# Who multiplies the first expert's rows and adds the tokens' own rows in the combine-and-scan stage

### What does this kernel compute?

```python
# end of layer 0: two experts of each token, weighted by their gates, and the token's own row
y_ord = y[e_ord, jnp.minimum(pos, C - 1)] * within[:, None].astype(y.dtype)
y_tk = y_ord.reshape(K, T, D).transpose(1, 0, 2)
cw = topw * within.reshape(K, T).T.astype(topw.dtype)
out = jnp.einsum('tk,tkd->td', cw, y_tk)
...
x = x + _L0_ffn_ref(_L0_cond_ref(...), ...)       # x1

# start of layer 1: the scan
conv = conv_b + sum((x_pad[:, k:k + L, :] * conv_w[k, 0] for k in range(K)))
proj = conv @ Wp + bp
B_t = jax.nn.softplus(proj[..., :N])
C_t = jnp.tanh(proj[..., N:])
u = x @ Ws + bs
...
state = decay * state + dt * b_t * u_t            # y_t = c_t * state
return y @ Wo + bo
```

### Which lines change?

For the pairs from n = 2 on, `half` is made in two operations. ScalarE multiplies `yk[0][j]` by the gate and writes `half[j]` (`scaled_rows`), and GpSimd adds `xr` to it in place (`halves`). VectorE makes only `whole`. `scaled_rows(n)` stands on ScalarE ahead of `body` of pair n - 2, so behind `out` of pair n - 3. `halves(n)` stands on GpSimd ahead of the gathers of pair n + 1. The pairs 0 and 1 are made as before. The arithmetic is the same but for rounding.

```diff
--- before.py
+++ after.py
@@ -881,6 +881,7 @@
     x_rows = [sem(f"x_rows{q}") for q in range(2)]
     half_ready, whole_ready, x1_turned, x1_out, x1_split, padded = (sem(n) for n in ("half_ready", "whole_ready", "x1_turned", "x1_out", "x1_split", "padded"))
     loaded = mem["scan_loaded"]
+    scaled = sem("rows_scaled")
     setup, bias_sum, bias_ready = sem("scan_setup"), sem("bias_sum"), sem("bias_ready")
     sp_step = sem("sp_step")
     part, conv_ready, bc_sum, u_sum = sem("part"), sem("conv_ready"), sem("bc_sum"), sem("u_sum")
@@ -932,6 +933,12 @@
             pool.wait_ge(x1_out, XO * (n + 1))
             b = slice(n * PAIR, (n + 1) * PAIR)
             pool.tensor_tensor(x1r[1][:, b, PAD:LP], x1[:, 1, b, PAD:LP], x1r[0][:, b, PAD:LP], ALU.subtract).then_inc(x1_split, 1)
+
+        def halves(n):
+            pool.wait_ge(x_rows[n % 2], 16 * (n // 2 + 1))
+            for j in range(TILES):
+                pool.wait_ge(scaled, TILES * (n - 2) + j + 1)
+                pool.tensor_tensor(half[j][:, :], half[j][:, :], xr[n % 2][:, j, :], ALU.add).then_inc(half_ready, 1)
 
         fetch(0)
         for k in range(KD):
@@ -944,6 +951,8 @@
         rest(0)
         fetch(1)
         for n in range(1, NP_):
+            if n >= 2:
+                halves(n)
             if n + 1 < NP_:
                 fetch(n + 1)
             rest(n)
@@ -968,6 +977,13 @@
                 b = bass.ds(n * PAIR + s, 1)
                 nc.scalar.activation(x1[:, :, b, PAD:LP].rearrange("p k o t -> p k (o t)"), p_x[:, :, :], ACT.Copy).then_inc(x1_out, 1)
                 nc.scalar.activation(x1r[0][:, b, PAD:LP].rearrange("p o t -> p (o t)"), p_x[:, 1, :], ACT.Copy).then_inc(x1_out, 1)
+
+        def scaled_rows(n):
+            for j in range(TILES):
+                act.wait_ge(gathered[j], 32 * n + 32)
+                act.wait_ge(whole_ready, TILES * (n - 1) + j + 1)
+                g = cw[:, n * PAIR + j // 2, 0, j % 2:j % 2 + 1]
+                nc.scalar.activation(half[j][:, :], yk[0][j][:, :], ACT.Copy, scale=g).then_inc(scaled, 1)
 
         def body(i, q):
             n = 2 * i + q
@@ -995,6 +1011,7 @@
         rows_out(1)
         for i in range(NP_ // 2 - 1):
             for q in range(2):
+                scaled_rows(i * 2 + q + 2)
                 body(i, q)
                 rows_out(i * 2 + q + 2)
                 out(i, q)
@@ -1035,11 +1052,12 @@
             return cw[:, bass.ds(n * PAIR + j // 2, 1), k, j % 2]
 
         def combine(n, q):
-            dve.wait_ge(x_rows[q], 16 * (n // 2 + 1) if isinstance(n, int) else n * 8 + 16 - 8 * q)
-            for j in range(TILES):
-                dve.wait_ge(gathered[j], 32 * n + 32)
-                V.scalar_tensor_tensor(half[j][:, :], yk[0][j][:, :], gate(n, j, 0), xr[q][:, j, :], ALU.mult, ALU.add).then_inc(half_ready, 1)
-            if not isinstance(n, int) or n:
+            if n < 2:
+                dve.wait_ge(x_rows[q], 16)
+                for j in range(TILES):
+                    dve.wait_ge(gathered[j], 32 * n + 32)
+                    V.scalar_tensor_tensor(half[j][:, :], yk[0][j][:, :], gate(n, j, 0), xr[q][:, j, :], ALU.mult, ALU.add).then_inc(half_ready, 1)
+            if n:
                 dve.wait_ge(x1_turned, PAIR * n)
             for j in range(TILES):
                 dve.wait_ge(half_ready, TILES * n + j + 1)
```

### What did one profiled run look like?

One profiled execution on the slowest core, in us unless ns is written; L12 is line 12 of the kernel. 1 busy time (PEld: TensorE's weight loads), 2 busy tenths in 40 slices (PEclk: granted clock), 3 DMA queues, 4 the chain that ended last, 5 costly groups with the idle time before them and its releaser, 6 DMA issues.

```text
span 2368.4 us, 56047 instructions
## 1 busy us (share of the span) xinstructions
PE 2115.3 (89%) x22090; PEld 1383.7 (58%) x22090; DVE 1779.3 (75%) x5457; ACT 1090.0 (46%) x3158; POOL 649.4 (27%) x531
## 2 busy tenths in 40 slices
PE   6888888884899999679879999999999999999996
PEld 5777777773788888533345444555454454444552
DVE  5555555556877787579769988889988889888894
ACT  2333333331232223135456655666556566555561
POOL 0000000002333331254233443234442334433340
PEclk9999999999999999799899999999999999999998
DMA  3000000011333333343100000000000000000000
GB/s 150 12 10 12 12 10 12 12 46 34 65 95 102 106 97 88 89 119 98 35 1 1 15 10 13 13 13 1 1 6 1 19 15 19 14 11 19 19 15 18
DMA packets 64036, 84.35 MB, mean 36 GB/s; under 512 B 14564, under 2 KB 52024, under 8 KB 63784
## 3 DMA queue, kind: packets, MB, share of 16 engines
q1 hardware_dynamic: 57256, 63.65, 8.9%
q0 software_dynamic: 6528, 17.25, 2.6%
HBM read 59.38 MB, written 21.50 MB: 34 GB/s over the span
## 4 chain that ended last, share of the span: by engine, by line
PE 37%; DVE 8%; ACT 3%; issue 2%; POOL 1%; DVEq 0%; POOLq 0%
PE bank L1514 10%; PE bank L1487 9%; PE bank L1588 4%; PE bank L1530 4%; PE bank L1564 2%; DVE pr L1819 2%; PE bank L1577 2%; DVE pr L1832 2%; PE bank L1557 1%; PE bank L1543 1%; PE bank L1555 1%; ACT qkT L1730 1%; DVE pr L1831 1%; DVE pT L1837 1%; POOL xn_raw L1423 1%
## 5 line engine op out<-in xcount | busy, mean ns | idle before, releaser
L718 ACT ACTIVATE gelu<-p_h,b 128x360 f32<-128x360 f32 x192 | 107.8, 562 | 271.0 <-PE p_h L653 253.7
L1438 POOL TENSOR_TENSOR qk_rows<-qk_rows,rs 128x512 f32<-128x512 f32 x128 | 162.0, 1271 | 132.6 <-DVE rs L1790 130.5
L1819 DVE CUSTOM_DVE_ANT_0 pr<-bank,mask 128x128 f32<-128x128 f32 (+1 forms) x512 | 158.2, 348 | 49.3 <-PE bank L1557 48.1
L241 ACT ACTIVATE t_f<-p_f 128x32 f32<-128x32 f32 x256 | 50.6, 198 | 267.7 <-PE p_f L169 267.7
L1443 POOL TENSOR_TENSOR qk_rows<-qk_rows,rn 128x512 f32<-128x512 f32 x128 | 162.9, 1306 | 24.0 <-ACT rn L1724 24.0
L804 POOL DMA_INDIRECT rin<-h_rows,tok x72 | 110.2, 1530 | 207.1 <-PE p_t L639 169.3
L506 POOL TENSOR_TENSOR in_sub<-in_sub,slot_consts 128x1152 f16<-128x1152 f16 (+1 forms) x2 | 8.1, 4064 | 558.4 <-DVE in_sub L498 558.4
L304 DVE SCALAR_TENSOR_TENSOR keep<-t_f,cell 128x32 f32<-128x32 f32 x256 | 49.4, 193 | 148.0 <-ACT t_f L241 148.0
L1419 POOL TENSOR_TENSOR xn_raw<-x 128x512 f32<-128x512 f32 x16 | 20.3, 1270 | 510.9 <-DVE x L1859 510.9
L669 PE MATMUL p_y<-w_hi,hid_hi 128*120 128x256 f16 x576 | 157.0, 273 | 0.0
L669 PE MATMUL p_y<-w_hi,hid_lo 128*120 128x256 f16 x576 | 157.0, 273 | 0.0
(11 more groups left out here) (327 smaller groups left out, 6951.4 us busy)
## 6 DMA issues: line engine op xcount, KB each, us to landing
w_raw<-in_L_ffn_W SPq DMA_DIRECT2D x16, 1024.0 KB, 9.6
expert_rows<-yout SPq DMA_DIRECT2D x24, 360.0 KB, 3.2
xt<-in_xT_tb SPq DMA_DIRECT2D x4, 1024.0 KB, 10.3
h_rows<-rows SPq DMA_DIRECT2D x32, 128.0 KB, 1.7
xr<-in_x_rows SPq DMA_DIRECT2D x8, 512.0 KB, 5.9
x_kept<-x SPq DMA_DIRECT2D x16, 256.0 KB, 2.9
x_chunk<-x_kept SPq DMA_DIRECT2D x16, 256.0 KB, 2.8
out_features<-x SPq DMA_DIRECT2D x16, 256.0 KB, 2.1
```

The source lines that it names most:

```text
L718: nc.scalar.activation(gelu[u % 3][:, :], p_h[u % 3][:, :], ACT.Gelu, bias=b1[c // CPE][:, j:j + 1], scale=1.0 / E_SCALE).then_inc(gelu_re ...
L1438: nc.gpsimd.tensor_tensor(t, t, rs[m % 2][:, :], ALU.add).then_inc(added, 1)
L1819: last = V.tensor_tensor_reduce(out=pr[g][b % 3][:, i:j], in0=bank[S_BANKS[g]][:, i:j], in1=mask[:, i:j], scale=-1.0, scalar=3e38, op0=ALU ...
```

### How fast was the old version?

| what | before |
|---|---|
| time, median of 3 runs | 2368.82 us (2367.44 to 2371.41) |
| profiled execution, its own time | 2370.16 us |
| its span in the trace | 2368.4 us |
| VectorE busy over the whole span | 1779.3 us (75%) |
| ScalarE busy | 1090.0 us (46%) |
| GpSimd busy | 649.4 us (27%) |
| TensorE busy | 2115.3 us (89%) |
| from 1060 to 1120 us: VectorE, ScalarE, GpSimd busy | 59.44, 28.19 and 30.83 us of 60 |

### What happened to the run time?

The edit cost 0.57% of the run time.

| | median | range | runs |
|---|---|---|---|
| before | 2368.01 us | 2363.84 to 2371.41 | 6 |
| changed | 2381.86 us | 2378.57 to 2383.68 | 6 |

The ratio is 1.0057, with a 95% interval of 1.0045 to 1.0069: by the medians the changed kernel is 13.85 us slower. The span of its profiled execution is 2380.3 us. VectorE is busy for 1774.8 us instead of 1779.3, ScalarE for 1100.0 instead of 1090.0 and GpSimd for 664.1 instead of 649.4. So the work moved, and the time grew.

A forecast was written before the change was run, and what follows sets the result against it. VectorE was taken to set the pace, with the moved work waiting behind its own product. From 2368.8 us, +12 us for pairs 4 to 7 and -1.6 us for pairs 2 and 3 gave about 2379 us, range 2374 to 2385 us.

The forecast's parts named there:

- Main cause: Steady pairs 4 to 7: ScalarE multiplies only after an output copy waiting on VectorE's product; about 3 us lost per pair, +12 us.
- The length of the chain: Steady pair, from the recurrence product's end to VectorE leaving the combine: about 6.2 us, against 3.1 us before.
- The additions: GpSimd's four 128x256 additions in a steady pair: about 0.6 us each, half of its 128x512 operation.
- The first multiplication: ScalarE's 128x256 multiplication behind the output copy: about 0.38 us, by the copy of that size, entered as 0.4 us.
- The early pairs: Pairs 2 and 3 have slack, by no output copy ahead and by a gather wait: -1.6 us in all.
- The gathers: Gathers start about 3 us later in each pair, but so does their use.
- The way to the other side: Halves ready before VectorE comes to them, as in pair 2: 9.5 us won, 2359.3 us; faster by over 0.2% had chance 0.03.
- The end: After the scan: the delay passes whole to the transformer, which starts when the scan ends.

### Why was the prediction right, and where a step was off?

The kernel was forecast at 2379 us, in a range of 2374 to 2385 us, and took 2381.86 us. The forecast loss was 10.2 us and the measured one 13.85 us.

**Main cause, as forecast.** The multiplications of pair n stand on ScalarE behind the output copy of pair n - 3. That copy waits for TensorE's product of `yy`, the last thing that VectorE makes ahead of the combine. Taking the halves off VectorE thus made VectorE wait for a chain that starts with its own last result. In a steady pair it went on to the convolution 7.06 us behind the product instead of 3.09 us. With the same operations and only ScalarE's order changed, so that the multiplications come ahead of the output copy, the kernel took 2368.2 us against 2367.54 us of before, and four pairs took 71.47 us instead of 87.31 us. That shows the cause: the place and not the amount of work. That it was no faster than before, with 1.58 us of VectorE's work gone from each pair, has other reasons, told below.

**The length of the chain, mis-sized.** From the end of the product to the convolution it was forecast at 6.2 us: 2.66 us until ScalarE is free, 0.4 us for the first multiplication, four additions of 0.6 us, and 0.7 us for hand-overs and the last `whole`. It took 7.06 us: 2.67, 0.64, 3.15 and 0.60 us. The additions were sized most wrongly. The 0.6 us were half of GpSimd's 128x512 operation (1.17 us), but a 128x256 addition took 0.73 us, and 0.91 us where it began while a `whole` ran on VectorE, a collision for which the forecast had no term. The first multiplication was late by 0.24 us: one took 0.50 us and not the 0.38 us of a PSUM copy of its size, and the hand-over to GpSimd came on top. That makes 3.97 us lost in a pair and not 3, or 15.8 us in four pairs and not 12.

**The early pairs, credited with a gain that did not come.** They were forecast at -1.6 us, from slack in both. With the change in pairs 2 and 3 alone the kernel took 2368.11 us against 2367.54 us. The interval of that ratio (0.9991 to 1.001) is some 2 us wide to either side and could hide the 1.6 us, but in the trace the stretch was only 0.26 us shorter. Pair 2 did save its four operations. VectorE then waited 1.30 us for `lz`, since ScalarE had waited for gathers ahead of the nonlinear parts (`zz` began at 1028.94, and at 1020.50 before), and after that 9.84 us for pair 3's additions. These stand behind the row copies of pair 2 and an output copy on ScalarE, and those behind TensorE, which projected without a gap and came to turning pair 2's rows 21.38 us behind the start of pair 1's convolution, against 21.41 us before. The operations saved could not bring this chain forward. The forecast had counted pair 3's wait for a gather as slack and had not looked for the chain that would end last in the gather's place. In the profiled execution of the whole change the stretch took 1.42 us more. There TensorE's first projection ran about 6 us at the low clock, from 1025.71 to 1031.66, against about 3 us before, and it turned the rows 23.06 us behind that start. Both had stood behind a TensorE wait of over 7 us. That the longer time at the low clock belongs to the change isn't shown; with pairs 2 and 3 alone it was about 3 us.

**The gathers.** They were forecast to start later in each pair without holding anything up, and that was so: from 1060 to 1140 us no multiplication of the changed kernel waited for one. There was little to spare: with the multiplications ahead of the output copy, the fourth of a steady pair waited 0.34 to 0.59 us for its gather.

**The way to the other side, mis-sized.** It was put as: halves ready in time, 9.5 us won, 2359.3 us. With the halves in time the kernel took 2368.2 us, and with the first-expert operations of pairs 2 to 7 left out altogether and nothing in their place 2362.03 us. Two things hold the gain back. First, a second loop is as long as VectorE's own: output product on TensorE, output copy, nonlinear parts and row copies on ScalarE, turning and projection on TensorE. It took 17.9 us a pair where VectorE's took 17.87, and it stayed at 17.9 with those operations gone, while VectorE's own pairs fell to 16.3 to 17.1 us. Second, additions on GpSimd beside VectorE's step lengthen that step from 3.47 to 5.09 us, which eats the 1.58 us saved.

**The end.** The delay passed to the transformer but for a little: from pair 6's convolution to the last product the changed kernel took 1.44 us less. Before, GpSimd's conversions for the next stage ran beside `bt` and `d`, which took 1.39 and 1.47 us instead of 0.68 and 0.74, as VectorE's timeline of before shows:

```profile
1134.28 1.39 DVE L1069 SCALAR_TENSOR_TENSOR bt<-zz,lz 64x512 f32<-64x512 f32 x1
1135.70 1.47 DVE L1072 SCALAR_TENSOR_TENSOR d<-bt,sp_v,uu 64x512 f32<-64x512 f32 x1
```

In the changed kernel the conversions fell beside the convolution, whose operations took 0.74 us as always.

### What carries over to other kernels?

An operation moved to an idle engine starts when that engine's program comes to it and not when its inputs are there. So look which wait stands ahead of it in the new order, and whether that wait hangs on the very engine that is to be relieved. Here one place forward in the order was worth the whole 14 us. And before work is taken off the busiest engine, measure the next loop: leave the work out altogether and see what is won, here 5.5 us of 9.5, of which the trace puts only 1.3 us in the steady pairs and behind them.

### What did the runs show of the hardware?

- VectorE and GpSimd slowed each other where both read two SBUF operands. With the additions beside VectorE's step, `d` took 1.10 us instead of 0.74, `yy` 1.03 instead of 0.68, and an addition 1.11 us on average. In the changed kernel an addition took 0.73 us, and 0.91 us where it began while a `whole` ran; that `whole` took 0.86 us instead of 0.47. The convolution, which reads one operand from PSUM, took its usual 0.74 us beside GpSimd's conversions. The Trainium skill, page "SBUF — State Buffer", section "SBUF: two separate sides", says that the two engines hold one pair of ports in turn, for a whole instruction, when VectorE reads two SBUF operands and GpSimd reads SBUF. The traces agree: both streams were lengthened when they met. Rows of the changed kernel, from the timelines of GpSimd and VectorE:

```profile
1090.96 0.73 POOL L941 TENSOR_TENSOR half<-half,xr 128x256 f32<-128x256 f32 x1 [7.20 <-ACT half L986]
1092.33 0.91 POOL L941 TENSOR_TENSOR half<-half,xr 128x256 f32<-128x256 f32 x1
1091.79 0.86 DVE L1064 SCALAR_TENSOR_TENSOR whole<-yk,cw_seq,half 128x256 f32<-128x256 f32 x1 [4.13 <-POOL half L941]
1094.31 0.47 DVE L1064 SCALAR_TENSOR_TENSOR whole<-yk,cw_seq,half 128x256 f32<-128x256 f32 x1
```

- TensorE's granted clock fell to the lower level (1.2 GHz) at some of its waits for ScalarE's row copies, and its 512-column matmuls then started 0.43 us apart instead of 0.22. With the additions left out it waited 2.92 us once, with no fall, and 3.26 to 3.28 us four times, with a fall each time (0.51 from 1074 to 1080 us). In the changed kernel the wait took 2.09 to 2.11 us five times, and the clock fell behind two of them. Before, it took 1.67 to 1.69 us four times, with no fall. A fall costs only what it adds to the longest chain: the steady pair of the changed kernel with the fall at 1100 us took 21.83 us like the others, as TensorE then merely no longer waited for VectorE's convolution, and the pair of 22.38 us without the additions was lengthened. The engines' windows of the changed kernel behind the two waits (length; PE, PEld, DVE, ACT, POOL busy; granted clock; DMA):

```profile
1100.00:1102.00 2.00, 2.00 (x7) 0.71 (x5) 2.00 (x5) 0.87 (x2) 1.48 (x2) 0.50 0.42 135
1144.00:1146.00 2.00, 2.00 (x7) 0.74 (x6) 2.00 (x4) 0.59 (x2) 1.33 (x2) 0.58 0.24 79
```
